# Recurrent layer with gated FFN on eight cores: carry copies moved to ScalarE, layer norm of the next step split in two

**Trace summary.** One profiled execution on the slowest core, in us unless ns is written; L12 is line 12 of the kernel. 1 busy time (PEld: TensorE's weight loads), 2 busy tenths in 40 slices (PEclk: granted clock), 3 DMA queues, 4 the chain that ended last, 5 costly groups with the idle time before them and its releaser, 6 DMA issues.

```text
span 4205.5 us, 61112 instructions; the slowest of 8 cores (4147.5 to 4205.5 us)
## 1 busy us (share of the span) xinstructions
PE 3182.4 (76%) x21760; PEld 2285.2 (54%) x21760; DVE 2225.5 (53%) x3641; ACT 982.0 (23%) x1894; POOL 22.3 (1%) x46
## 2 busy tenths in 40 slices
PE   2402678787968879696978879796977979697898
PEld 1201356564837466473847556483846647383767
DVE  5760183846557373755648283655637375554601
ACT  3102223122213222221322212221322222122322
POOL 0010000000000000000000000000000000000000
PEclk9755789898989978897988987798997889898999
DMA  5775367483937466492837566393846649293776
GB/s 145 184 154 143 115 210 217 153 261 110 288 123 250 151 210 191 142 289 90 281 120 254 187 188 213 111 288 122 255 146 206 195 144 287 96 284 115 243 226 229
DMA packets 409225, 800.90 MB, mean 190 GB/s; under 512 B 50528, under 2 KB 50528, under 8 KB 406880
## 3 DMA queue, kind: packets, MB, share of 16 engines
q1 hardware_dynamic: 361184, 738.26, 56.1%
q10 hardware_dynamic: 41984, 41.95, 2.9%
q0 software_dynamic: 5760, 16.78, 2.6%
HBM read 755.01 MB, written 58.72 MB: 193 GB/s over the span
## 4 chain that ended last, share of the span: by engine, by line
PE 53%; DVE 23%; DMA 11%; issue 6%; ACT 5%; DVEq 1%; ACTq 1%; SPq 0%; POOL 0%; POOLq 0%
PE PB L741 22%; PE PA L781 10%; PE PB L781 9%; PE PB L540 7%; DMA h<-W 3%; DVE s_b L812 3%; DMA out<-xsl 2%; DMA sc_w<-h 2%; DVE g_b L826 2%; PE PB L663 2%; DMA xsl<-x 2%; DVE vv L688 2%; DVE vv L682 2%; DVE g_b L681 1%; DVE tmp L679 1%
## 5 line engine op out<-in xcount | busy, mean ns | idle before, releaser
L741 PE MATMUL PB<-xnf,wslot 128*128 128x256 bf16 x8192 | 998.3, 289 | 250.9 <-DVE vv L688 247.1
L741 PEld LDWEIGHTS PB<-xnf,wslot 128*128 128x128 bf16 x8192 | 847.4, 104 | 403.8 <-issue 263.9
L751 ACT ACTIVATE h<-PB,b_tab 128x256 bf16<-128x256 f32 x1024 | 484.6, 473 | 1462.6 <-PE PB L741 1413.3
L812 DVE SCALAR_TENSOR_TENSOR s_b<-xnf,d_tab,s_b 128x256 f32<-128x256 bf16 x256 | 124.1, 485 | 798.8 <-ACT g_b L795 775.2
L781 PE MATMUL PA<-h,wslot 128*128 128x256 bf16 x4096 | 482.3, 278 | 45.0 <-ACT h L751 44.5
L781 PE MATMUL PB<-h,wslot 128*128 128x256 bf16 x4096 | 482.4, 278 | 0.0
L781 PEld LDWEIGHTS PA<-h,wslot 128*128 128x128 bf16 x4096 | 405.2, 99 | 106.5 <-issue 53.7
L781 PEld LDWEIGHTS PB<-h,wslot 128*128 128x128 bf16 x4096 | 407.8, 100 | 53.5
L663 PE MATMUL PA<-xnf,wslot 128*128 128x512 bf16 x1024 | 267.3, 424 | 102.9 <-DVE vv L688 102.9
L679 DVE TENSOR_TENSOR tmp<-cS,PB 128x512 f32<-128x512 f32 x64 | 44.0, 687 | 557.5 <-PE PB L663 552.2
L540 PE MATMUL PB<-xsre,wslot 128*128 128x512 bf16 x1024 | 281.0, 424 | 74.7 <-ACT s_b L550 46.5
(11 more groups left out here) (85 smaller groups left out, 2504.9 us busy)
## 6 DMA issues: line engine op xcount, KB each, us to landing
wslot<-sc_w SPq DMA_DIRECT2D x256, 2048.0 KB, 11.2
wslot<-sc_b SPq DMA_DIRECT2D x32, 2048.0 KB, 11.5
wslot<-sc_c SPq DMA_DIRECT2D x32, 2048.0 KB, 11.8
xsl<-x SPq DMA_DIRECT2D x32, 1024.0 KB, 5.6
out<-xsl ACTq DMA_DIRECT2D x32, 1024.0 KB, 5.3
h<-W POOLq DMA_DIRECT2D x8, 1024.0 KB, 13.9
sc_w<-h SPq DMA_DIRECT2D x8, 1024.0 KB, 8.4
h<-W POOLq DMA_DIRECT2D x32, 256.0 KB, 4.4
```

The lines of the kernel that those rows point to most:

```text
L741: inst = nc.tensor.matmul(bank[:, 0:256], pslot(jw)[:, kk * 1024 + ml * 128: kk * 1024 + (ml + 1) * 128], xnf_p[:, kk * NSUP + sub * NSUB: ...
L751: ev = S(lambda m2=mi, b=bank: nc.scalar.activation(h1[:, m2 * NSUB:(m2 + 1) * NSUB], b[:, 0:256], AF.Relu, bias=b1_tab[:, m2:m2 + 1]))
L812: nc.vector.scalar_tensor_tensor(s_b[:, m2 * NSUP + sub * NSUB: m2 * NSUP + sub * NSUB + NSUB], xnf_p[:, m2 * NSUP + sub * NSUB: m2 * NSUP ...
```

**Starting point.**

| what | value |
|---|---|
| runs of the kernel, us | 4202.4 and 4436.47 (median 4319.44) |
| the profiled execution, us | 4206.6 |
| its span on the slowest core, us | 4205.5 (the others 4147.5 to 4201.2) |
| granted TensorE clock, by core | 0.855 to 0.877 of full speed |
| TensorE busy | 3182.4 us, 76% |
| VectorE busy | 2225.5 us, 53% |
| ScalarE busy | 982.0 us, 23% |
| chain that ended last, by engine | PE 53%, DVE 23%, DMA 11%, issue 6%, ACT 5% |

**Reference program.**

```python
xn = _layernorm(x, axis=-1)                    # x: (8, 8192, 1024), f32
# recurrent branch: per feature p a complex scan along the sequence
Bu = einsum('ph,blh->blp', (B_re + 1j*B_im) * exp(gamma_log)[:, None], xn)
xs[l] = Lambda * xs[l-1] + Bu[l]               # Lambda = exp(-exp(nu)+1j*exp(theta))
s = einsum('hp,blp->blh', C_re + 1j*C_im, xs).real + D * xn
# FFN branch: 1024 -> 4096 -> 1024
h = relu(einsum('bsh,hi->bsi', xn, W1) + b1)
g = silu(einsum('bsi,ih->bsh', h, W2) + b2)
x = x + s * g
```

**Patch.**

1. The two copies that save the last column of each scan into `carry` move from VectorE (`tensor_copy`, L626 and L628) to ScalarE (`activation` with Identity). The ScalarE copies wait for the second scan; the VectorE code that later reads `carry` or overwrites `vv` waits for the ScalarE copies.
2. `emit_ln_s` is split in `emit_ln_sqrt`, `emit_norm01` and `emit_norm23`. The statistics of the first 256 tokens of step k+1 are taken right after the rotation tables are advanced (within the first FFN half), their square root and normalization after the second half. The square root and normalization of the other 256 tokens come in the next iteration behind the C evictions, and go to `g_b`, no longer into `xn_tok` after its first transposes.

```diff
@@ emit_ln_s is split
-    def emit_ln_s(kk, h):
-        xslk = xsl[kk % 2]
+    def emit_ln_sqrt(kk, h):
...
-        if h == 0:
-            SX(VE, m_ln)
-            SX(TE, xnT_done_m)
...
+    def emit_norm01(kk):
+        xslk = xsl[kk % 2]
+        SX(VE, m_lnfin[(kk, 0)])
+        SX(TE, xnT_done_m)
+        m_norm = 0
+        for tb in range(2):
+            m_norm = S(lambda t=tb: nc.scalar.activation(
+                xn_tok[:, t * H:(t + 1) * H],
+                xslk[:, t * H:(t + 1) * H],
+                AF.Identity, scale=carry[:, 20 + t:21 + t],
+                bias=carry[:, 24 + t:25 + t]))
+        m_norm_of[kk] = m_norm
+
+    def emit_norm23(kk):
+        xslk = xsl[kk % 2]
+        SX(VE, m_lnfin[(kk, 1)])
+        m_norm = 0
+        for t in (2, 3):
+            m_norm = S(lambda t2=t: nc.scalar.activation(
+                g_b[:, (t2 % 2) * H:(t2 % 2) * H + H],
+                xslk[:, t2 * H:(t2 + 1) * H],
+                AF.Identity, scale=carry[:, 20 + t2:21 + t2],
+                bias=carry[:, 24 + t2:25 + t2]))
+        m_norm23_of[kk] = m_norm
@@ after the C evictions
             piece_done(jc0, last_cx)
             piece_done(jc1, last_cx)
+            if has_cur:
+                emit_ln_sqrt(k, 1)
+                emit_norm23(k)
 
         if has_cur:
             TX(SE, m_norm_of[k])
             for sub in range(2):
+                src_tok = xn_tok if sub == 0 else g_b
                 if sub == 1:
-                    SX(TE, TE.n)
-                    for t in (2, 3):
-                        m_n3 = S(lambda t2=t: nc.scalar.activation(
-                            xn_tok[:, (t2 % 2) * H:(t2 % 2) * H + H],
...
-                    TX(SE, m_n3)
+                    TX(SE, m_norm23_of[k])
@@ emit_rest
+                VX(SE, carry_s_prev[m])
                 rb, vrb = bass.broadcast_tensor_aps(r_tab[:, m:m + 1], vrr)
...
-                V(lambda mm=m, a=vrr: nc.vector.tensor_copy(
-                    carry[:, 2 * mm:2 * mm + 1], a[:, NSUP - 1:NSUP]))
-                carry_cp[m] = V(lambda mm=m, a=vii: nc.vector.tensor_copy(
-                    carry[:, 2 * mm + 1:2 * mm + 2], a[:, NSUP - 1:NSUP]))
+                m_sc = V(lambda a=vii, d0=rb2, d1=vib, mm=m:
+                         nc.vector.tensor_tensor_scan(
+                             a, d0, d1, carry[:, 2 * mm + 1:2 * mm + 2],
+                             ALU.mult, ALU.add))
+                SX(VE, m_sc)
+                S(lambda mm=m, a=vrr: nc.scalar.activation(
+                    carry[:, 2 * mm:2 * mm + 1], a[:, NSUP - 1:NSUP],
+                    AF.Identity))
+                carry_s[m] = S(lambda mm=m, a=vii: nc.scalar.activation(
+                    carry[:, 2 * mm + 1:2 * mm + 2], a[:, NSUP - 1:NSUP],
+                    AF.Identity))
@@ before vv is overwritten
+                if m >= 3:
+                    VX(SE, carry_s[m - 3])
+                else:
+                    VX(SE, carry_s_prev[(6, 7, 5)[m]])
@@ the FFN block
                     if sub == 0:
                         emit_rot(k + 1)
+                        emit_ln_v(k + 1, 0)
             g_ev = new_gev
             du_last[(k - 1) % 2] = VE.n
+            if k + 1 < NSTEP:
+                emit_ln_sqrt(k + 1, 0)
+                emit_norm01(k + 1)
@@ end of the iteration
         if k + 1 < NSTEP:
-            emit_ln_v(k + 1, 0)
-            emit_ln_s(k + 1, 0)
+            if not has_prev:
+                emit_ln_v(k + 1, 0)
+                emit_ln_sqrt(k + 1, 0)
+                emit_norm01(k + 1)
             emit_ln_v(k + 1, 1)
-            emit_ln_s(k + 1, 1)
```

More of the change, by code:

```diff
@@ L196, in emit_rot @@
         rt = vv[0][:, 0:NSUP]
+        VX(SE, carry_s[6])
         for m in range(CH):
@@ L228, in emit_ln_v @@
         m_veps_of[(kk, h)] = VE.n
-    def emit_ln_s(kk, h):
-        xslk = xsl[kk % 2]
+    m_lnfin = {}
+    m_norm23_of = {}
+    def emit_ln_sqrt(kk, h):
         map_ = sbap(tmp[0], 16 + 4 * h, [[NSUP, 128], [2, 2]])
@@ L241, in emit_ln_s @@
             a, b, c2, ALU.mult))
-        V(lambda a=nm2: nc.vector.tensor_scalar(a, a, -1.0, None, ALU.mult))
-        m_ln = VE.n
-        if h == 0:
-            SX(VE, m_ln)
-            SX(TE, xnT_done_m)
[L247 to L256, removed]
+        m_lnfin[(kk, h)] = V(lambda a=nm2: nc.vector.tensor_scalar(
+            a, a, -1.0, None, ALU.mult))
+    def emit_norm01(kk):
[21 more added lines that the diff above has]
+        m_norm23_of[kk] = m_norm
     chain_done = 0
-    carry_cp = [0] * CH
+    carry_s = [0] * CH
+    carry_s_prev = [0] * CH
     sevac_last = 0
@@ L323, in build_program @@
     emit_ln_v(0, 1)
-    emit_ln_s(0, 0)
-    emit_ln_s(0, 1)
+    emit_ln_sqrt(0, 0)
+    emit_norm01(0)
+    emit_ln_sqrt(0, 1)
+    emit_norm23(0)
     CEXT = CH * NSUP
@@ L579, in build_program @@
                                bk * 512 + tbl * 128 + 128],
-                            xn_tok[:, (tb % 2) * H + c * 128:
-                                   (tb % 2) * H + (c + 1) * 128],
+                            src_tok[:, (tb % 2) * H + c * 128:
+                                    (tb % 2) * H + (c + 1) * 128],
                             ident[:, :])
@@ L693, in build_program @@
             emit_rest(CH - 1)
+            carry_s_prev = list(carry_s)
             vmul_mark_prev = vmul_mark
```

**Outcome.** The edit cost 11.9% of the run time.

The changed kernel is slower: 1.119 times the time before, 95% interval 1.106 to 1.133. It took 4678.3 to 4741.8 us, the kernel before in the same series 4180.7 to 4224.2 us. (Some executions are left out of every time and comparison here, because one die of the chip ran at a lower granted clock in them, or because they took over 1.5% more than the fastest one.)

A forecast was written before the change was run, and what follows sets the result against it. VectorE's scans bound the time until W1 starts, then TensorE bounds the step, held up by ScalarE's delayed evictions. Sum: 4205 + 630 of stall and restart - 105 of gains = 4730 us, between 4650 and 4810.

The forecast's parts named there:

- The main cause: W1 in the FFN: carry copies ahead of ScalarE's W1 evictions wait for the last scan; TensorE stands 40 us, 15 steps, 600 us.
- The slow restart: TensorE after the long idle in W1: it restarts slowly, adding 2 us a step, 30 us in all.
- The gain of the C stage: C stage no longer waits for the square root: gains of 46.5 us of waits and some 25 us of slow restarts.
- The wait for the second normalization: The 68.3 us wait mostly returns as a wait for evictions behind it in ScalarE's order; gain taken as 12 us.
- Fewer copies on VectorE: Ahead of block 5, three pairs of copies leave VectorE: a gain of 1.5 us a step, 24 us.
- The base: Starting time of the whole kernel before the change, to which losses and gains were applied: 4205 us.

**Why the prediction was right.**

The forecast was 4730 us, from 4650 to 4810, slower by over 2% with a chance of 0.95. The kernel took 1.119 times its time before (4678 to 4742 us).

**The main cause, as forecast: two tiny copies per scan, moved to ScalarE, hold up the evictions of W1.** ScalarE runs its instructions in the order in which they are emitted, and the copies that save each scan's last column were emitted ahead of the evictions of the first FFN half. The last pair waits for the last of eight pairs of scans. TensorE fills its four PSUM banks, none is emptied, and VectorE ends that last scan 38.8 us later (2448.0 and 2486.8 us in the step read here); only when the two copies behind it (0.2 us each) are through does ScalarE empty the first bank. The trace after the change shows this wait 15 times, 603.1 us in all and 40.13 us in the step read here. The forecast was 40 us in 15 steps, 600 us. With the copies alone, on the old layer norm, the wait was 603.5 us and the kernel took 4773 to 4810 us; with the copies back on VectorE and the rest of the change kept, it was zero and the kernel took 4077 to 4087 us. The Trainium skill, "PSUM — Partial Sum Buffer", section "Engine vs sequencer instructions", says that the queues of ScalarE and VectorE are strict first in, first out; the trace agrees, for ScalarE is idle for most of the 40 us beside four full banks. It does not show that the queue alone does this: the program also makes each ScalarE instruction wait for the one before it, and no run here leaves that wait out.

**The place in the order is the cause, not the engine or the number of copies.** The rest of the change was kept in all that follows. With the copies of blocks 0 to 3 alone on ScalarE the wait is 0.41 us in one step and 6.9 us in all, and the kernel took 4065 to 4118 us. With those of blocks 0 to 5 it is 25.2 us a step and 4448 us or 4469 us; with all eight, 40.2 us. And seven pairs on ScalarE, with the three of blocks 5 to 7 emitted behind the W1 evictions, took 4072 to 4077 us, a shade under the kernel with all copies on VectorE (4077 to 4087 us; the intervals of the two ratios, 0.971 to 0.984 and 0.974 to 0.984, overlap).

**The slow restart was sized a little low.** After so long an idle TensorE restarts slowly, and I added 2 us a step, 30 us, for it. In the step read here, from the third bank's first matmul to the first W2 matmul it is 29.1 us before (2225.65 to 2254.76) and 72.0 us after (2444.46 to 2516.43). That is 42.9 us more, 40.1 us of it the wait: so 2.7 us a step. Over the 15 steps this stretch sums to 1081.1 us after; less the 603.1 us of waits that is 478.0 us, against 438.0 us on the fastest core before (2.7 us a step more) and 449.3 us on the slowest (1.9 us). TensorE runs the first 4 us after its wait at a granted clock of 0.50, the 1.2 GHz level, and 0.98 after that.

**The gain of the C stage came as forecast.** Before, ScalarE stood waiting for the next tokens' statistics ahead of the C evictions, and TensorE with it; I took 46.5 us of waits and 25 us of slow restarts. This is ScalarE's wait before, in the layer norm's square root:

```profile
ACT L237 <- DVE carry L226: 162.8, 15, 11.7
```

The C stretch fell from 514.6 to 438.8 us, 76 us. With the copies on VectorE it is 437.5 us, and with the copies alone, on the old layer norm, 513.2 us: the gain is the layer norm's alone. With the copies alone the C matmuls wait 52.4 us for ScalarE and are busy 529.5 us; with the whole change that wait is gone and they are busy 509.9 us. These two account for 72 of the 74.4 us between the two kernels, and the 20 us of the second fit the slow restarts.

**The wait for the second normalization moved, it did not shrink.** Before, transposes waited 68.3 us for it in all. I took 12 us as the gain and called the rest a wait for evictions behind it. It came to nothing: the transposes now wait 60.0 us for those evictions, and the stretch to the B matmuls sums to 233.6 us where it was 231.9. ScalarE has the same two normalizations and sixteen evictions to do there, in another order. The term was oversized by about 12 us.

**Fewer copies on VectorE gave 23 us of my 24.** Three pairs of copies leave VectorE ahead of block 5, and I took 24 us for them. From the first B product's arrival at VectorE to the first W1 matmul, 15 steps sum to 602.3 us before and 586.5 us after. The same sum is 585.5 to 586.5 us in the four other kernels with the early copies on ScalarE, and 602.2 us in the one with all on VectorE. That is 16 us, for the two pairs that lie ahead of W1's first matmul. The third pair lies between it and the first matmul of the third bank, and this stretch sums to 193.1 us before and 185.7 us after, 7 us less. The rest of the 27.8 us by which the stretch from B to W1 shrank lies ahead of VectorE's first product: 75.3 us before, 63.1 us after. That part differs by core (61.4 to 75.8 us on the eight cores before, 55.3 to 64.5 us after), and I had no term for it.

**The base was high.** I started from 4205.5 us, the slowest core of the profiled execution, while the others of it took as little as 4147.5 us, and the kernel before took 4159 to 4186 us in the later series. The slowest core ran part of its matmuls at a lower granted clock, as in the middle of this FFN (TensorE alone: the stretch, its length, busy us with the matmuls, granted clock, share of the DMA engines, GB/s):

```profile
1560.00:1600.00 40.00, 36.73 (x269) 0.79 0.83 258
1600.00:1640.00 40.00, 38.51 (x295) 0.81 0.78 236
```

By the 4147.5 us core the W1 stretches grew by 632.7 us (1165.2 to 1797.9), and the C stage shrank by 85.0, B to W1 by 19.9; with that base the sum I made comes to about 4672 us. So the base, some 58 us high, accounts for the excess of 4730 us over the 4678 to 4683 us that all runs but one took, and the other terms together were some 10 us short.

**What to carry to other kernels.**

An instruction moved to an idle engine takes a place in that engine's order, and everything emitted behind it waits for what it waits for. So ask not what it costs there (0.2 us here) but when its input is ready and what stands behind it: if the next work on that engine empties buffers for the bounding engine, the move costs the whole time between the two, here 40 us a step. When such a move is wanted, emit it behind that work, or move only the part whose input is ready before the buffers fill, as with four of eight pairs here.

**What the runs showed that was not expected.**

The start of the B stage comes at either clock level, and how often it comes at the full one differs by kernel, and by core within a kernel. On the slowest core of the changed kernel it is 3.79 us from the first B matmul to VectorE's first product in steps that start at the full clock, and 4.1 to 6.7 us in others. There 11 of 15 steps took 3.8 us; before it was 6 of 15, and with four pairs on ScalarE 2 of 15. These rows of the windows (the start of the B stage in one step, TensorE alone, before and then after; the columns are the stretch, its length, busy us with the matmuls, the granted clock, the share of the DMA engines and GB/s) show a start at the low level and one at the full level:

```profile
2167.00:2173.00 6.00, 5.42 (x19) 0.70 0.51 196
```

```profile
2658.00:2664.00 6.00, 5.56 (x26) 1.00 0.59 226
```

The 0.70 is a mean: the clock is at 0.50, the level of 1.2 GHz, up to 2170 us and at 1.00 from 2171 us on.

Over 15 steps these starts sum, on the eight cores of one execution, to 55.3 to 64.5 us in the changed kernel, 61.4 to 75.8 us before, 58.8 to 74.4 us with all copies on VectorE, 70.6 to 80.9 us with the three late pairs behind the evictions and 79.1 to 85.5 us with four pairs on ScalarE. By the medians of the cores, 67.7 and 80.8 us, the kernel with four pairs gives back 13 of the 16 us that it gains behind these starts on the kernel with all copies on VectorE, which fits their nearly equal times. What sets the level at that point was not tried.
